# State-space scan with its product held in PSUM, and a threshold search with the experts on the partitions

**Profiler page.** How to read it: one execution, slowest core, us unless ns; L and a number is a source line. 1 busy time by engine, 2 the same in 40 slices (tenths; PEclk the granted TensorE clock), 3 DMA queues, 4 the chain that set the end, 5 groups by cost and what they waited for, 6 DMA issues and landing times. The chain is left out here.

```text
span 3293.2 us, 47183 instructions
## 1 busy us (share of the span) xinstructions
PE 2207.4 (67%) x11440; PEld 792.4 (24%) x11440; DVE 2268.9 (69%) x3653; ACT 1284.4 (39%) x1683; POOL 886.7 (27%) x1111
## 2 busy tenths in 40 slices
PE   3398868888864999972405666655657569998522
PEld 1121122222122333331301111111113223333312
DVE  6512237888866677757457999999974837776672
ACT  6579915555542355520013222222212315555000
POOL 2100000000022233320124666666630303333102
PEclk7699968999976999965656666677769759999556
DMA  4322201111123111110120000000000411111203
GB/s 137 95 59 65 60 20 29 33 38 34 32 59 105 36 42 43 43 65 24 38 56 0 1 0 0 0 0 0 0 0 0 123 50 40 44 45 31 80 0 93
DMA packets 131969, 133.28 MB, mean 40 GB/s; under 512 B 18240, under 2 KB 120768, under 8 KB 131648
## 3 DMA queue, kind: packets, MB, share of 16 engines
q1 hardware_dynamic: 130624, 129.88, 13.5%
q0 software_dynamic: 1280, 2.62, 0.3%
HBM read 68.73 MB, written 57.02 MB: 38 GB/s over the span
## 5 line engine op out<-in xcount | busy, mean ns | idle before, releaser
L558 ACT ACTIVATE h_pr<-h_s 128x1024 f32<-128x1024 f32 x512 | 492.4, 1023 | 283.0 <-PE h_s L604 279.5
L687 DVE TENSOR_REDUCE layer_attn_top<-layer_attn_m 128x1 f32<-128x384 f32 (+3 forms) x768 | 452.3, 594 | 170.9 <-PE layer_attn_m L583 156.2
L558 ACT ACTIVATE layer_attn_pr<-layer_attn_s 128x1024 f32<-128x1024 f32 (+3 forms) x512 | 348.4, 703 | 347.9 <-PE layer_attn_s L604 345.2
L1931 POOL TENSOR_TENSOR all_v<-ss_st,ss_c_sb 128x512 f32<-128x512 f32 x256 | 401.3, 1574 | 235.9 <-DVE ss_st L1868 235.9
L1868 DVE TENSOR_TENSOR_SCAN ss_st<-ss_decay,ss_bu 128x512 f32<-128x512 f32 x256 | 444.1, 1735 | 0.0
L687 DVE TENSOR_REDUCE h_top<-h_m 128x1 f32<-128x512 f32 x512 | 325.4, 679 | 87.3 <-PE h_m L579 86.7
L542 POOL TENSOR_SCALAR_AFFINE_SELECT layer_attn_pr<-layer_attn_pr 128x256 f32<-128x256 f32 x512 | 208.0, 407 | 518.5 <-ACT layer_attn_pr L558 516.7
L579 PE MATMUL layer_attn_m<-layer_attn_ks,layer_attn_qs 64*128 64x128 bf16 (+3 forms) x1024 | 274.7, 309 | 50.2 <-DMA layer_attn_ks<-stack_k 50.2
L1636 PE MATMUL ss_u<-ss_stack,ss_spread 96*128 96x512 bf16 x256 | 126.4, 503 | 230.0 <-DVE ss_bu L1860 229.1
L616 PE MATMUL h_o<-h_pr,h_vq 128*32 128x512 f32 x2048 | 273.6, 606 | 0.9 <-ACT h_pr L558 0.9
L604 PE MATMUL h_s<-h_qs,h_ks 64*128 64x512 bf16 x1024 | 253.7, 386 | 29.3 <-ACT h_pr L558 21.1
(11 more groups left out here) (332 smaller groups left out, 3143.8 us busy)
## 6 DMA issues: line engine op xcount, KB each, us to landing
layer_attn_qs<-stack_q SPq DMA_DIRECT2D x128, 98.0 KB
h_ks<-stack_k SPq DMA_DIRECT2D x128, 96.0 KB
stack_q<-layer_prep_q_part SPq DMA_DIRECT2D x96, 128.0 KB, 2.3
stack_k<-layer_prep_k_part SPq DMA_DIRECT2D x96, 128.0 KB, 2.3
layer_attn_ks<-stack_k SPq DMA_DIRECT2D x128, 96.0 KB
expert_planes<-layer_experts_in_zeros SPq DMA_DIRECT2D x16, 512.0 KB, 2.9
h_qs<-stack_q SPq DMA_DIRECT2D x64, 98.0 KB
stack_q<-hp_q_part SPq DMA_DIRECT2D x48, 128.0 KB, 2.3
```

Of the source, the lines that this page charges most:

```text
L558: act.activation(pr[n % 4][:, :, 0:S - lo], s_ps[n % 2][:, :, 0:S - lo], ACT.Exp, scale=scale)\
L687: dve.tensor_reduce(to, m, AX.X, ALU.max, negate=True).then_inc(m_read, 1)
L1931: pool.tensor_tensor(hc[j % HC], st[j % RING][:, :], c_sb[f][:, :], ALU.mult)\
```

**Timings so far.**

- time, median of 3 runs (lowest to highest): 3282.21 us (3279.61 to 3295.57)
- profiled execution: its own time, its span: 3294.96 us, 3293.2 us
- mean granted TensorE clock: 0.795
- busy over the span: PE, DVE, ACT, POOL: 67%, 69%, 39%, 27%
- VectorE scan, L1868: 256 instructions, 444.1 us busy, mean 1735 ns
- VectorE product, L1860: 256 instructions, 169.4 us busy, mean 667 ns
- GpSimd product with c, L1931: 256 instructions, 401.3 us busy, mean 1574 ns
- u matmul, L1636: 256 instructions, 126.4 us busy, mean 503 ns

**Reference program.**

```python
# state-space layer: 16 groups, 16 states for each of 256 channels, 512 time steps
delta = softplus(repeat(delta_g)); A = -exp(A_log)
expA  = exp(clip(delta[..., None] * A, -10, 10))
frac  = where(abs(deltaA) < 1e-4, delta[..., None], (expA - 1) / (A + 1e-12))
Bu    = frac * (b * u[..., None])
h_t   = expA_t * h_{t-1} + Bu_t            # scan over time
y_t   = sum(h_t * c_t, axis=-1)

# experts: TOP_K = 2 of E = 8 for each of 4096 tokens; an expert keeps its CAP = 160 largest gates
g, eidx = top_k(softmax(logits), 2)
masked  = where(fe[None, :] == arange(E)[:, None], fg[None, :], -inf)
vals, idx = top_k(masked, CAP)
```

**Modification.** In `space_scan` the product is written back into the PSUM bank that holds u, and the scan reads it there; the ring of three `bu` tiles in SBUF goes, u has three banks in place of two (the third is taken from `b_ps`: b is now computed into `d_ps`, later in the half-batch), and `st` has four buffers in place of three. A bank of u is now free for the next matmul when the scan that reads it has ended, where it was free after the product. With 16 channels on three banks, channel 15 takes bank 1, which channel 13 had.

In `route` the gates are transposed once, so that a partition holds one expert (partition p has expert p mod 8) and 256 token gates lie along the free axis. A candidate is then one scalar of a partition: three VectorE instructions compare and count in one, a bfloat16 matmul with `same` sums the 16 partitions of an expert, and the rest of a turn works on tiles of 3 columns and 1 column. After the search the threshold is split in two 15-bit halves, spread back to all partitions by a matmul, and put together.

```diff
+same=at[:, None] % E == at[None, :] % E, lead=at[:, None] == np.arange(E)[None, :]
...
 TRY = (1 << DIGIT) - 1
-cand, step, found = (sc.sb(n, [P, TRY, E], I32) for n in "cand step found".split())
-floor, keep = (sc.sb(n, [P, E], I32) for n in ("floor", "keep"))
-count, need = sc.sb("count", [P, TRY, E]), sc.sb("need", [P, E])
-tried = sc.sb("tried", [P, TRY, TILES, E])
+HALF = 15
+cand, step, found = (sc.sb(n, [P, TRY], I32) for n in "cand step found".split())
+low, keep = (sc.sb(n, [P, 1], I32) for n in ("low", "keep"))
+halves, floors = sc.sb("halves", [P, 2], I32), sc.sb("floors", [P, 2, E], I32)
+floor, split = sc.sb("floor", [P, E], I32), sc.sb("split", [P, 2, E])
+hits, same = sc.sb("hits", [P, TRY], BF16), sc.sb("same", [P, P], BF16)
+held, tried = sc.sb("held", [P, TILES * E]), sc.sb("tried", [P, TRY, TILES * E], BF16)
+count, need = sc.sb("count", [P, E]), sc.sb("need", [P, E])
...
 tiles, zero = sc.sb("tiles", [P, E, TILES]), sc.sb("zero", [P, TILES])
-c_ps, r_ps, t_ps = sc.ps("c_ps", [P, TRY * E]), sc.ps("r_ps", [P, TILES * E]), sc.ps("t_ps", [P, TILES * E])
+g_ps, f_ps = sc.ps("g_ps", [P, TILES * E]), sc.ps("f_ps", [P, 2, E])
+c_ps, n_ps, r_ps, t_ps = sc.ps("c_ps", [P, TRY]), sc.ps("n_ps", [P, E]), sc.ps("r_ps", [P, TILES * E]), sc.ps("t_ps", [P, TILES * E])
...
 ties_at = []
-SE = Steps(sc.sem("search"), "cand hit count found step keep floor")
+SE = Steps(sc.sem("search"), "hit0 low hit1 hit2 found step keep cand")
+gate_at, halves_at = [], []
...
                                       op0=ALU.add, op1=ALU.add))
-        then(dve.memset(floor[:, :], 0))
+        gate_at.append(done[0])
+        then(dve.memset(low[:, :], 0))
+        then(dve.memset(keep[:, :], 0))
         for k in range(TRY):
-            then(dve.memset(step[:, k, :], (k + 1) << (BITS - DIGIT)))
+            then(dve.memset(step[:, k:k + 1], (k + 1) << (BITS - DIGIT)))
+        then(dve.tensor_copy(cand[:, :], step[:, :]))
+        then(dve.tensor_copy(same[:, :], PACK_F.of(wt, "same")))
+        dve.wait_ge(helped, 3)
+        then(dve.tensor_copy(held[:, :], g_ps[:, :]))
...
         with nc.vector.Fori(0, BITS // DIGIT) as n:
-            dve.wait_ge(SE.sem, SE.at(n - 1, "floor"))
-            dve.tensor_tensor(cand[:, :, :], floor[:, :].unsqueeze(1).to_broadcast([P, TRY, E]), step[:, :, :],
-                              ALU.bitwise_or).then_inc(*SE("cand"))
-            dve.wait_ge(SE.sem, SE.at(n, "cand"))
-            dve.tensor_tensor(tried[:, :, :, :], gate[:, :, :].unsqueeze(1).to_broadcast([P, TRY, TILES, E]),
-                              cand[:, :, :].bitcast(F32).unsqueeze(2).to_broadcast([P, TRY, TILES, E]),
-                              ALU.is_ge).then_inc(*SE("hit"))
-            dve.wait_ge(SE.sem, SE.at(n, "hit"))
+            dve.wait_ge(SE.sem, SE.at(n - 1, "cand"))
             dve.wait_ge(PS.sem, PS.at(n - 1, "count"))
-            dve.tensor_reduce(count[:, :, :], tried[:, :, :, :].rearrange("p k t e -> p k e t"), AX.X, ALU.add)\
-               .then_inc(*SE("count"))
+            for k in range(TRY):
+                dve.tensor_scalar(tried[:, k, :], held[:, :], cand[:, k:k + 1].bitcast(F32), 0.0, ALU.is_ge, ALU.add,
+                                  accum_out=hits[:, k:k + 1]).then_inc(*SE(f"hit{k}"))
+                if k == 0:
+                    dve.tensor_tensor(low[:, :], low[:, :], keep[:, :], ALU.bitwise_or).then_inc(*SE("low"))
             dve.wait_ge(PS.sem, PS.at(n, "count"))
-            dve.scalar_tensor_tensor(out=found[:, :, :].rearrange("p k e -> p (k e)"), in0=c_ps[:, :],
-                                     scalar=float(CAP), in1=step[:, :, :].rearrange("p k e -> p (k e)"),
+            dve.scalar_tensor_tensor(out=found[:, :], in0=c_ps[:, :], scalar=float(CAP), in1=step[:, :],
...
             dve.wait_ge(SE.sem, SE.at(n, "found"))
-            dve.tensor_scalar(step[:, :, :], step[:, :, :], DIGIT, None, ALU.logical_shift_right)\
+            dve.tensor_scalar(step[:, :], step[:, :], DIGIT, None, ALU.logical_shift_right)\
                .then_inc(*SE("step"))
-            dve.tensor_reduce(keep[:, :], found[:, :, :].rearrange("p k e -> p e k"), AX.X, ALU.max)\
-               .then_inc(*SE("keep"))
+            dve.tensor_reduce(keep[:, :], found[:, :], AX.X, ALU.max).then_inc(*SE("keep"))
             dve.wait_ge(SE.sem, SE.at(n, "keep"))
-            dve.tensor_tensor(floor[:, :], floor[:, :], keep[:, :], ALU.bitwise_or).then_inc(*SE("floor"))
-        dve.wait_ge(SE.sem, SE.at(BITS // DIGIT - 1, "floor"))
+            dve.scalar_tensor_tensor(out=cand[:, :], in0=step[:, :], scalar=keep[:, :], in1=low[:, :].to_broadcast([P, TRY]),
+                                     op0=ALU.bitwise_or, op1=ALU.bitwise_or).then_inc(*SE("cand"))
+        dve.wait_ge(SE.sem, SE.at(BITS // DIGIT - 1, "cand"))
+        then(dve.tensor_tensor(low[:, :], low[:, :], keep[:, :], ALU.bitwise_or))
+
+        then(dve.tensor_scalar(halves[:, 0:1], low[:, :], HALF, None, ALU.logical_shift_right))
+        then(dve.tensor_scalar(halves[:, 1:2], low[:, :], (1 << HALF) - 1, None, ALU.bitwise_and))
+        then(dve.tensor_tensor(split[:, :, :], halves[:, :].unsqueeze(2).to_broadcast([P, 2, E]),
+                               PACK_F.of(wt, "lead").unsqueeze(1).to_broadcast([P, 2, E]), ALU.mult))
+        halves_at.append(done[0])
+        dve.wait_ge(helped, 4)
+        then(dve.tensor_copy(floors[:, :, :], f_ps[:, :, :]))
+        then(dve.tensor_scalar(floors[:, 0, :], floors[:, 0, :], HALF, None, ALU.logical_shift_left))
+        then(dve.tensor_tensor(floor[:, :], floors[:, 0, :], floors[:, 1, :], ALU.bitwise_or))
...
         then(dve.tensor_tensor(tie[:, :, :], gate[:, :, :], least, ALU.is_equal))
-        then(dve.tensor_reduce(count[:, 0, :], by_expert(over), AX.X, ALU.add))
+        then(dve.tensor_reduce(count[:, :], by_expert(over), AX.X, ALU.add))
...
-        dve.wait_ge(helped, 4)
-        then(dve.tensor_scalar(need[:, :], c_ps[:, 0:E], -1.0, float(CAP), ALU.mult, ALU.add))
+        dve.wait_ge(helped, 7)
+        then(dve.tensor_scalar(need[:, :], n_ps[:, :], -1.0, float(CAP), ALU.mult, ALU.add))
...
-        dve.wait_ge(helped, 6)
+        dve.wait_ge(helped, 9)
...
-        dve.wait_ge(helped, 7)
+        dve.wait_ge(helped, 10)
...
         PS.lead(pe)
+        pe.wait_ge(dve_done, gate_at[0])
+        for half in range(2):
+            pe.transpose(g_ps[:, half * P:(half + 1) * P], flat(gate)[:, half * P:(half + 1) * P],
+                         PACK_F.of(wt, "ident")).then_inc(helped, 1)
         with nc.tensor.Fori(0, BITS // DIGIT) as n:
-            pe.wait_ge(SE.sem, SE.at(n, "count"))
-            pe.matmul(c_ps[:, :], ones, count[:, :, :].rearrange("p k e -> p (k e)"), start=True, stop=True)\
-              .then_inc(*PS("count"))
+            pe.wait_ge(SE.sem, SE.at(n, f"hit{TRY - 1}"))
+            pe.matmul(c_ps[:, :], same[:, :], hits[:, :], start=True, stop=True).then_inc(*PS("count"))
+        pe.wait_ge(dve_done, halves_at[0])
+        pe.matmul(f_ps[:, :, :].rearrange("p k e -> p (k e)"), ones, split[:, :, :].rearrange("p k e -> p (k e)"),
+                  start=True, stop=True).then_inc(helped, 1)
         pe.wait_ge(dve_done, ties_at[0])
-        pe.matmul(c_ps[:, 0:E], ones, count[:, 0, :], start=True, stop=True).then_inc(helped, 1)
+        pe.matmul(n_ps[:, :], ones, count[:, :], start=True, stop=True).then_inc(helped, 1)
...
     STACK = 3 * 4 * GH
-    HC, RING = 8, 3
+    HC, RING, STATES = 8, 3, 4
+
+    BANK = [j % RING for j in range(GS - 1)] + [1]
+    PRIOR = [max((n for n in range(j - GS, j) if BANK[n % GS] == BANK[j])) for j in range(GS)]
...
 stack = [[sc.sb(f"stack{f}{q}", [STACK, S], BF16) for q in range(SETS)] for f in range(HALF)]
-bu, st = ([sc.sb(f"{n}{i}", [P, S]) for i in range(RING)] for n in ("bu", "st"))
+st = [sc.sb(f"st{i}", [P, S]) for i in range(STATES)]
...
 z_ps = [sc.ps(f"z{i}", [P, S]) for i in range(2)]
-d_ps, b_ps, m_ps, y_ps = (sc.ps(f"{n}_ps", [P, S]) for n in "dbmy")
-u_ps = [sc.ps(f"u{i}", [P, S]) for i in range(2)]
+d_ps, m_ps, y_ps = (sc.ps(f"{n}_ps", [P, S]) for n in "dmy")
+u_ps = [sc.ps(f"u{i}", [P, S]) for i in range(RING)]
...
-PP, AP = steps("pe_prep", "d c b " + by_set("s")), steps("act_prep", "p0 abs soft p1 one log c s0 s1 decay s2 s3")
+PP, AP = steps("pe_prep", "d c s0 s1 b s2 s3"), steps("act_prep", "p0 abs soft p1 one log c s0 s1 decay s2 s3")
...
             pe.wait_ge(AI.sem, AI.at(b, "in1"))
-            pe.wait_ge(DP.sem, DP.at(2 * b + f - 1, "delta"))
+            pe.wait_ge(DP.sem, DP.at(2 * b + f - 1, "fb"))
...
         def b_of(b, f):
-            pe.wait_ge(DP.sem, DP.at(2 * b + f - 1, "fb"))
-            params(b, f, "b", b_ps)
+            pe.wait_ge(DP.sem, DP.at(2 * b + f, "delta"))
+            params(b, f, "b", d_ps)
...
                 pe.wait_ge(AP.sem, AP.at(i, f"s{q}"))
-            pe.wait_ge(DS.sem, DS.at(i, f"bu{j - 2}") if j >= 2 else DS.at(i - 1, f"bu{GS - 2 + j}"))
```

(27 more changed lines are left out.)

**Outcome.** Run time went down by 4.4%.

The changed kernel took 3132.74 us, the median of three runs (3130.28 to 3164.26), against 3282.21 us before: a ratio of 0.9557, 95% interval 0.9477 to 0.9638.

The account below looks back on a forecast made before the run. It took two stages to set the end: the state-space stage, where VectorE runs almost without a gap, and the search, where nothing runs beside the chain. 3282 - 89 - 45 = 3148 us, 3095 to 3195 in 8 of 10 cases.

Parts of the forecast that it names:

- VectorE's scan lost time to GpSimd: State-space stage: with its product in PSUM the scan falls from 1735 to about 1200 ns, worth 137 us.
- What comes back: State-space stage: waits for u on VectorE, 3 us for each of 16 half-batches, about 48 us.
- two groups between two u matmuls: State-space stage: VectorE waits where two TensorE bursts lie between u matmuls; part of the 48 us.
- The reuse of one bank by channels 13 and 15: State-space stage: VectorE waits at channel 15, whose bank has just been in use; part of the 48 us.
- The groups it priced: TensorE bursts in the state-space stage: 63 sums of states at 1.6 us each, 15 delta projections at 2.7 us each.
- its own rule: Beside GpSimd, an instruction with both inputs in SBUF loses time; one with an input in PSUM does not.
- the sum for the stage: State-space stage: 137 us gained by the scan, about 48 us given back in waits, net 89 us less.
- The search: Both search calls: a turn falls from 4.50 to some 2.7 us, thirty turns save 54 us, net 45 us less.
- The three comparisons: Search turn: three fused comparisons of a third of the elements, about 0.36 us each, 1.1 us in all.
- The step after the matmul: Search turn: the forecast term here was a bfloat16 matmul taking about 0.3 us less.
- Transposes, copies and the spreading back: Search: added work costing about 4.5 us in each of two calls.
- every u matmul exposed behind its scan: State-space stage, slower case: 256 x 0.8 = 205 us lost against 182 gained, about 3305 us; chance of slower 0.02.

**Why the prediction was right, and which terms it missed.**

- **The main cause of the gain.** VectorE's scan no longer waits for GpSimd, which gave 134.7 of the 149.5 us. The prediction said that VectorE's scan lost time to GpSimd because both inputs lay in SBUF, that with the product in PSUM it would fall from 1735 to about 1200 ns, and that this is worth 137 us. Measured: 1209 ns, 444.1 to 309.4 us in all, 134.7 us. With the product alone put back into SBUF the scan's median was 1684 ns again, and with GpSimd's product cut to 8 columns in the kernel before it was 1211 ns though both inputs lay in SBUF. The two runs together show the cause: a scan that reads both inputs from SBUF while GpSimd multiplies in SBUF is held up. In the trace of the kernel before, 232 of the 256 scans started while GpSimd was in an instruction, and each took 1.08 to 1.09 us longer than what was left of it; the other 24 took 1.19 to 1.22 us. The Trainium skill, page "SBUF — State Buffer", section "Who interferes with whom", states that a VectorE instruction with two SBUF inputs contends with a GpSimd instruction that reads SBUF, that one with at most one does not (outside VectorE's two-port modes), and that the order of issue decides which of the two is held up. The traces here agree: the longest scan took 2284 ns with two inputs in SBUF and 1220 ns with one, and GpSimd's product took 1.63 us instead of 1.26 where a VectorE step with two SBUF inputs came first. That it is GpSimd's reads and not its writes, no run here shows, since the narrowed product cut both.
- **What comes back.** It said that u's banks, freed by the scan and no longer by the product, let TensorE's bursts show, other matmul groups that lie between two u matmuls, about 48 us. Measured: 57.2 us of waits, 9 us more. The kind of place was named rightly, two groups between two u matmuls: with the sums of states moved away from two of these bursts the waits fell to 34.2 us and the stage by 22 us. The reuse of one bank by channels 13 and 15, which the prediction also named, was worth only 4.9 us; the largest single place, 19.0 us, is where a sum of states and the next batch's input projection stand together at the start of the second half. The groups it priced were only in part the ones that cost: a delta projection, priced at 2.7 us, stands alone behind channel 3 and made VectorE wait 1.1 us in the whole stage. So the 48 us is a round estimate, 3 us for a half-batch where 3.6 were measured, that came near with some luck.
- **A term that was left out.** A softplus step with both inputs in SBUF, 16 times 1654 ns, fell to 699 ns: 15.3 us that the prediction didn't have, though its own rule covers it. In the kernel before, GpSimd was in an instruction when this step came; now GpSimd's starts after it. Against it stand 4.5 us of longer products. So that the sum for the stage, 89 us, came near the measured 92.7 us is in part luck: an omitted gain (15.3 us) offset a scan gain 2.3 us short, longer products (4.5 us) and waits 9 us over. The 4 us still missing are smaller terms, of them 2.8 us of waits for `fb` that are gone.
- **The search.** It forecast 2.7 us a turn in place of 4.50 and 45 us net. Measured: 2.74 us, and 23.5 and 24.9 us in the two calls, 48.4 us. The terms that the forecast named for a turn give 2.82 us (4.50 less 1.38 for comparison and count and 0.3 for the matmul), not the 2.7 it went on with. Inside the turn the terms were off both ways. The three comparisons take 1.42 us up to the matmul (forecast 1.1), since one takes 0.48 us and its count a further instruction of 0.09. The step after the matmul waits 0.28 us where it waited 0.71 (0.43 us less; forecast 0.3). The steps behind that, on tiles of 3 columns and 1 column, are 0.17 us shorter, which had no term. Transposes, copies and the spreading back were put at 4.5 us a call and came to about 3 us (the 15 turns, at their mean length, saved 26.6 and 28.2 us in the two calls, the stretches 23.5 and 24.9); this is most of why the search gave 48.4 us and not 45.
- **The total.** Forecast 134 us less, 3148 us; measured 149.5 us less by the medians (119 to 172 by the interval), 141.1 us in the changed stretches of the profiled executions. Of the 15 us by which the forecast missed the median, 7 lie in these stretches; the rest is not traced. The strongest way in which the kernel would have become slower, every u matmul exposed behind its scan at 0.8 us, did not come about: VectorE waited in 48 of 256 channels.

**What to carry to other kernels.**

When VectorE and GpSimd work at the same time, look at the spread of an instruction's durations, not at its mean: the scan, 1.2 us at its shortest and 2.3 us at its longest, was waiting inside its own duration, and the list of waits showed none of it. Giving it one input in PSUM took the wait away without moving any work; which bank it then holds, and for how long, is the price, and it showed as waits behind the longest bursts of TensorE, which can be spread out. In the search, a chain of short dependent steps, putting the experts on the partitions turned wide compares and reductions into a scalar compare with its own count; of the 2.74 us of a turn that remain, 1.42 are these compares, and 1.32 a matmul and the small steps behind it with their gaps.

**What the runs showed of the hardware that I had not expected.**

- A compare with a scalar that also counts took 476 ns for 256 float32 columns and a separate 86 ns to read the count, where a compare of two tensors of 768 columns without a count had taken 957 ns (319 ns per 256).
- The second causal attention, which no kernel here touches, doesn't take the same time in all the profiles. With the feed-forward before it, from the last scan to the second search, it took 659.4 to 691.8 us; rows by windows over its attention (busy times of PE, PEld, DVE, ACT, POOL, then granted clock, DMA share, GB/s), first the kernel with the sums moved, then the changed kernel:

```profile
2393.00:2955.30 562.30, 447.12 (x2816) 187.72 (x2816) 391.00 (x734) 226.76 (x336) 158.46 (x329) 0.86 0.20 60
```

```profile
2415.00:3004.20 589.20, 475.15 (x2816) 188.59 (x2816) 392.06 (x735) 227.46 (x336) 158.44 (x329) 0.81 0.19 58
```

The other engines do the same work in the same time; TensorE is busy 28 us longer at a granted clock of 0.81 against 0.86, a mix of its two levels, 1.2 and 2.4 GHz, and the stretch is 27 us longer. What sets the mix is not settled by these runs. A change of 20 us in this kernel is therefore better read from its own stretch than from the whole time.
